# Macaron block with a state-space mixer on one core: ScalarE's exponential of the decay rows moved from the middle of its tile to the end

**Profiler page.** One profiled execution on the slowest core, in us unless ns is written; L12 is line 12 of the kernel. 1 busy time (PEld: TensorE's weight loads), 2 busy tenths in 40 slices (PEclk: granted clock), 3 DMA queues, 4 the chain that ended last, 5 costly groups with the idle time before them and its releaser, 6 DMA issues.

```text
span 1633.5 us, 35828 instructions
## 1 busy us (share of the span) xinstructions
PE 1605.9 (98%) x9768; PEld 1351.6 (83%) x9768; DVE 1203.7 (74%) x2314; ACT 1117.3 (68%) x2185; POOL 860.7 (53%) x560
## 2 busy tenths in 40 slices
PE   8899999999999999999999999999999999999998
PEld 6778888888888888888888888888888888888876
DVE  7678864888568884788748885588756887488865
ACT  6888844888268862888538893588727885388833
POOL 3157740777327771477516783077723776157720
PEclk9999999999999999999999999999999999999999
DMA  3243501443033520444114440243303442043301
GB/s 111 71 147 119 154 17 62 140 129 121 14 94 119 154 71 13 124 133 130 49 32 139 142 130 7 76 140 119 115 13 104 134 133 67 13 148 119 122 14 52
DMA packets 71996, 154.86 MB, mean 95 GB/s; under 512 B 8960, under 2 KB 25472, under 8 KB 71936
## 3 DMA queue, kind: packets, MB, share of 16 engines
q1 hardware_dynamic: 71936, 154.22, 30.1%
HBM read 151.57 MB, written 2.62 MB: 94 GB/s over the span
## 4 chain that ended last, share of the span: by engine, by line
PE 93%; DVE 3%; issue 2%; ACT 1%; DMA 0%; POOL 0%; ACTq 0%; SPq 0%; DVEq 0%; POOLq 0%
PE psP L449 47%; PE psD L729 20%; PE psD L668 7%; PE psX L675 6%; PE psX L635 5%; PE psX L614 3%; PE psX L748 1%; PE psR L457 1%; PE psP L471 1%; DVE hidT L1270 1%; DVE bn_st L1173 1%; DMA residual<-in_x 0%; PE psX L464 0%; PE psX L449 0%; DVE residual L1238 0%
## 5 line engine op out<-in xcount | busy, mean ns | idle before, releaser
L449 PE MATMUL psP<-hT_hi,wt_hid 128*128 128x512 f32 x1008 | 345.9, 404 | 0.0
L449 PE MATMUL psP<-hT_hi,wt_gate 128*128 128x512 f32 x1024 | 333.7, 397 | 3.8 <-DVE hidT L1270 3.6
L729 PE MATMUL psD<-wo_hi,yg_split 128*128 128x512 f32 x1024 | 326.8, 393 | 0.1
L1016 ACT ACTIVATE scores<-scores,neg_cs_tok 128x128 f32<-128x128 f32 x1024 | 319.3, 390 | 0.8
L1270 DVE SCALAR_TENSOR_TENSOR hidT<-psP,conv_w,hidT 128x511 f32<-128x511 f32 x378 | 282.5, 749 | 44.4 <-ACT hidT L798 20.4
L1629 POOL TENSOR_SCALAR_AFFINE_SELECT scores<-cs_rows 128x1024 f32<-128x1024 f32 x128 | 154.6, 1230 | 248.4 <-PE psD L668 207.9
L992 ACT ACTIVATE yg_split<-yg 128x512 fp32r<-128x512 f32 x128 | 80.0, 631 | 278.0 <-PE psD L729 223.1
L1651 POOL TENSOR_TENSOR hid_dt_decay<-hid_dt,decay_tok 128x384 f32<-128x384 f32 x128 | 104.2, 836 | 276.5 <-DVE hid_dt L1422 241.8
L449 PEld LDWEIGHTS psP<-hT_hi,wt_gate 128*128 128x128 f32 x1024 | 193.7, 189 | 43.1 <-issue 3.8
L729 PEld LDWEIGHTS psD<-wo_hi,yg_split 128*128 128x128 f32 x1024 | 192.2, 188 | 43.0 <-DVE yg_split L1393 2.4
L449 PEld LDWEIGHTS psP<-hT_hi,wt_hid 128*128 128x128 f32 x1008 | 190.2, 189 | 37.6
(11 more groups left out here) (211 smaller groups left out, 2823.8 us busy)
## 6 DMA issues: line engine op xcount, KB each, us to landing
cs_rows<-running_sums SPq DMA_DIRECT2D x128, 512.0 KB, 5.2
decay_rows<-running_sums SPq DMA_DIRECT2D x128, 192.0 KB, 3.4
raw_hid<-in_in_proj_t SPq DMA_DIRECT2D x66, 256.0 KB, 2.6
raw_gate<-in_in_proj_t SPq DMA_DIRECT2D x64, 256.0 KB, 5.5
wo_raw<-in_out_proj_t SPq DMA_DIRECT2D x64, 256.0 KB, 3.0
residual<-in_x SPq DMA_DIRECT2D x4, 512.0 KB, 5.8
raw_b<-in_in_proj_t SPq DMA_DIRECT2D x8, 256.0 KB, 2.6
raw_c<-in_in_proj_t SPq DMA_DIRECT2D x8, 256.0 KB, 2.8
```

The source lines that it names most:

```text
L449: last = pe.matmul(dst, w, h[:, a, cols], start=(n == 0), stop=(n == 3 * KD - 1))
L729: mm = pe.matmul(psD[:, m % 2], y, w[:, kt], start=(hf == 0 and n == 0), stop=(hf == 1 and n == 11))
L1016: last_i = act.activation(LM[:, h, b, c], LM[:, h, b, c], ACT.Exp, bias=nct[:, k, bass.ds(2 * t + h, 1)])
```

**Timings so far.**

- time, median of 3 runs: 1634.31 us (1633.64 to 1638.33)
- profiled execution: 1635.31 us, span 1633.5 us
- PE busy: 1605.9 us, 98% of the span
- PEld busy: 1351.6 us, 83%
- DVE busy: 1203.7 us, 74%
- ACT busy: 1117.3 us, 68%
- POOL busy: 860.7 us, 53%
- chain that ended last: PE 93%, DVE 3%, issue 2%, ACT 1%

**Task.**

```python
proj = jnp.einsum('bsd,od->bso', h, in_proj_w)            # gate, hidden, B, C, dt
hBC = jax.nn.silu(causal_conv(hBC, conv_w, conv_b))
...
A_cs = jnp.cumsum(Ac, axis=-1)
L = jnp.exp(segsum(Ac))
M = jnp.einsum('bcihn,bcjhn->bcijh', Ch, Bh) * jnp.transpose(L, (0, 2, 3, 4, 1))
Y_diag = jnp.einsum('bcijh,bcjhp->bcihp', M, hc)
...
Y_off = jnp.einsum('bclhn,bchpn,bhcl->bclhp', Ch, prev_states, jnp.exp(A_cs))
y = (Y_diag + Y_off).reshape(b, S, H_M, P_M)[:, :s] + D_res
...
yg = y * jax.nn.silu(gate)                                # then a norm by group
out = jnp.einsum('bsd,od->bso', y, out_proj_w)
return residual + out
```

**Modification.** In ACT's part of the tile the call of `decay_in` goes from behind the last exponential of the scores to the end of the tile, behind the two gates and the high half of the next gate weight. Its waits, its operands and what it signals stay the same. The last tile has no next gate weight; there it follows the second gate.

```diff
                 decay_exp(1, 0)
                 tap_next(1)
                 decay_exp(1, 1)
-                decay_in()
                 if not last:
                     act.wait_ge(rawh_in, 16 * (t + 3))
                     apart(act)
...
                     act.wait_ge(rawg_in, 16 * (t + 2))
                     apart(act)
                     hi(raw_g, WTg, wtg_hi)
+                decay_in()
```

**After the run.** The kernel now needs 0.71% more time.

The kernel became slower: 1647.47 us, median of 6 runs (1645.38 to 1648.48), against 1635.45 us for 6 runs of the kernel before (1633.64 to 1638.33). The ratio is 1.0071, with a 95% interval of 1.0058 to 1.0084: about 12 us.

A forecast was written before the change was run, and what follows sets the result against it. PE was taken to bound the kernel, busy 1605.9 of 1633.5 us. Ordinary tiles added nothing, table loads fell into ACT's idle time, and the start added 1 to 2 us once: 1634.8 us, between 1631.5 and 1639.5.

The forecast's parts named there:

- The ordinary tile: In each of 64 tiles: DVE's product starts 0.1 to 0.2 us later, PE's transposes don't wait; 64 times nothing.
- The table loads: On ACT: the next tile's 1.28 us load moves earlier; a group's end gains two, some 2.6 us, within 6.97 us idle.
- What is left is the start: At the kernel's start: PE's one wait of 1.0 us for DVE's product may grow by 1 to 2 us once.
- The rival named in the prediction: In 64 tiles: POOL's later addition delays `hid_dt_decay` by 0.2 us each, 13 us, 1647 us; slower had chance 0.10.

**Why the prediction was wrong.**

The forecast was no measurable change, 1634.8 us between 1631.5 and 1639.5; the measured time was 1647.47 us, 12 us more than before.

- **The ordinary tile was right in its length, and the slip was sized too small.** It was argued that the exponential would end about where DVE's product began, that the product would slip by 0.1 to 0.2 us, and that PE would not feel it. The product slipped by 0.33 us, and the tile kept its 16.63 us. The slip mattered for what the sum left out: DVE's product had now to wait for ScalarE.
- **The table loads were right.** The load at the start of the tile went to the end of the one before, and the extra pair at a group's end fell into idle time of ScalarE: from the fourth group's first output product to the next group PE took 62.09 us in both kernels.
- **The step that failed** is "What is left is the start": all 64 tiles were taken for the ordinary one, and the group's last tile was left out. (The one wait of 1.0 us for the product that was put at the start stands in the last tile of all, at 1545.97 us; it grew to 1.3 us.) There DVE makes two low halves of the outputs between its product and `hid_dt`, at the same time as POOL adds the product of the tile before. One of the two has to stand back. Before the change it was POOL, whose addition took 3.27 us while the two low halves took 1.29. After it DVE stood back: 2.93 us for the low halves, 2.06 for the addition. When POOL stood back, `hid_dt_decay` started 2.17 us behind the transposes instead of the ordinary tile's 1.66, and PE did not wait for it. When DVE stood back, `hid_dt` started 1.7 us later, `hid_dt_decay` followed at 3.33 us and DVE's convolution came late too, and PE waited for both. Each group's last tile grew by 1.2 us, 8.4 us in seven groups.
- **This order is the main cause, and it was shown from both sides.** With the change kept and POOL made to wait for the low halves in that tile, the kernel took 1638.02 us. With the old place of the exponential and DVE made to wait for POOL's addition there, it took 1644.32 us, against 1636.06 for the kernel before.
- **What turned the order** is that DVE's product now has to wait for ScalarE's exponential, by 0.25 us in that tile. In the kernel before, with the product held back by another wait and ScalarE left as it was, the low halves took 2.93 us and the kernel 1647.23 us (that wait was 0.93 us long, so part of this time is its own). With ScalarE's high halves held back instead, the low halves kept 1.29 us; that kernel took 1640.12 us, for ScalarE's scores and convolution tap came late with them.
- **The rival named in the prediction** had the right number, 1647 us, for another reason: it let a later addition on POOL delay `hid_dt_decay` by 0.2 us in all 64 tiles. In the ordinary tile `hid_dt_decay` started 1.66 us behind the transposes in both kernels. It was late in the last tiles alone, and by way of DVE.

The Trainium skill, SBUF — State Buffer, section Who interferes with whom, says that a DVE instruction with two inputs in SBUF contends with a POOL instruction that reads SBUF, and that issue order decides which of the two blocks. The trace agrees that one is held until the other is done: a low half took up to 2.342 us where the median one takes 0.692, and in the fourth group's last tile the two ended 1.15 us behind POOL's addition (782.90 against 781.75), no longer than the 1.29 us that two take unhindered. By that rule alone the order would be read from the starts, and there the trace doesn't agree: POOL's addition starts 0.28 us ahead of the low halves in both kernels.

What stays open: the other 3.5 us between the two spans. 1.6 us of it lie in the final product, where the granted clock was 0.93 instead of 1.00 over a stretch of some 25 us. ScalarE's move is not needed for that: with the old place of the exponential and DVE made to wait for POOL's addition, the clock there was 0.94 too, and with the product held back it was 0.87 over the 13 us of the last tile and 1.00 in the final product. With the order put back, and with the high halves held back, it was 1.00 in both places. Each is one profiled execution, and the mean clock of whole executions of the kernel before ranges from 0.993 to 0.998, so it is not shown that the turned order brings the lower clock about. With the order put back by POOL's wait 0.2 us for each last tile remained.

**What to carry to other kernels.**

An instruction that moves by a microsecond on an engine with idle time can still decide who goes first where two other engines meet; look for such a meeting in every kind of tile, the first and the last of a group too, and not only in the one that repeats most. A pair of durations that trade places (one line's total up by about as much as another's goes down, here 13 us on DVE against 11 on POOL) is a mark of it. If the order matters, fix it with a wait: one more wait on POOL gave back 9 of the 12 us.

**What the runs showed of the hardware.**

- Starts in the profile do not tell which of the two engines stands back. In both orders the addition's start lay 1.26 us behind the product's, and the low halves' start 0.28 us behind the addition's; the durations alone tell: 3.27 and 1.29 us, or 2.06 and 2.93 us. In both the addition started 0.32 or 0.33 us into DVE's low half of the gate weight (L1188), which took 0.69 us either way.
- What went with the change of sides, in the four kernels where no added wait fixed the order of these two, was whether DVE's product, two instructions ahead, had to wait (0.25 and 0.93 us: DVE stood back) or followed at once on its forerunner (before, and with the high halves held back: POOL stood back). Why a wait that far ahead decides it was not shown.
- In the final product of the kernel after, eight matmuls in a row took 0.51 to 0.78 us instead of 0.39 us, at the lower of TensorE's two levels (1.2 against 2.4 GHz), and the mean granted clock of that window was 0.93. Right ahead of them PE had waited 2.69 us, which it did before too; some 25 us further ahead, in the last tile, it had waited 1.32 and 1.39 us, where it had waited 0.98 and 0.69 us before.
